# A decoder layer on eight cores: the calls of four engines in another order, and 164 dummy matmuls instead of 64

**Profiler page.** The page is one execution under the profiler, slowest core; times in us unless marked ns, Lnnn a source line. Parts: engine busy times, 40 slices in busy tenths (PEclk is TensorE's granted clock), DMA queues, the critical chain, the costliest instruction groups (busy, mean ns, idle before and its releaser), DMA issues.

```text
span 111.6 us, 2179 instructions; the slowest of 8 cores (110.1 to 111.6 us)
## 1 busy us (share of the span) xinstructions
PE 85.1 (76%) x820; PEld 58.2 (52%) x820; DVE 90.0 (81%) x198; ACT 57.6 (52%) x111; POOL 60.7 (54%) x66
## 2 busy tenths in 40 slices
PE   0419969999998997799999999997568400796760
PEld 0418957667666766376564665753425200466740
DVE  5968297899967999279989898999996959689951
ACT  4001048316885066639987667747771155347530
POOL 5358860005807215763979689892299380794000
PEclk9999999999999999999999999999999955569997
DMA  2898999996000000000000000000000000000011
GB/s 79 231 215 237 270 350 197 290 292 192 22 6 0 0 0 0 0 6 3 3 0 0 6 0 0 6 0 0 0 0 0 0 0 3 6 0 0 0 37 46
DMA packets 2408, 6.95 MB, mean 62 GB/s; under 512 B 268, under 2 KB 492, under 8 KB 2014
## 3 DMA queue, kind: packets, MB, share of 16 engines
q1 hardware_dynamic: 2386, 6.81, 22.1%
q10 hardware_dynamic: 12, 0.02, 0.1%
HBM read 6.59 MB, written 0.23 MB: 61 GB/s over the span
## 4 chain that ended last, share of the span: by engine, by line
PE 50%; DVE 37%; issue 6%; POOL 3%; ACT 2%; POOLq 0%; DVEq 0%
PE scores L1136 9%; PE W L976 5%; PE scores L1130 4%; PE scores L1145 4%; PE scores L1201 3%; DVE negmax L497 3%; DVE den L503 3%; PE HO L1160 2%; PE W L1095 2%; DVE xn L382 2%; DVE raw_w L540 2%; PE scores L1033 2%; DVE b_amax L546 2%; DVE b_sc L511 2%; PE HO L988 2%
## 5 line engine op out<-in xcount | busy, mean ns | idle before, releaser
L278 POOL TENSOR_TENSOR pr<-ex_room,rden 125x896 f32<-125x896 f32 x12 | 20.6, 1745 | 6.6 <-DVE rden L507 4.2
L261 POOL TENSOR_TENSOR w_t<-raw_w,w_inv 128x1024 f32<-128x1024 f32 x6 | 11.6, 1933 | 16.7 <-DVE w_inv L423 14.8
L497 DVE TENSOR_REDUCE negmax<-scores 125x56 bf16<-125x896 f32 x12 | 13.1, 1090 | 4.3 <-PE scores L1136 4.2
L266 POOL TENSOR_TENSOR q_w<-w_r,w_sc 128x1024 bf16<-128x1024 bf16 x6 | 11.4, 1912 | 6.7 <-DVE w_r L429 6.7
L787 ACT ACTIVATE ex_room<-scores 125x896 f32<-125x896 f32 x12 | 11.0, 920 | 6.3 <-PE scores L1145 5.6
L503 DVE TENSOR_REDUCE den<-ex_room 125x56 f32<-125x896 f32 x12 | 12.5, 1069 | 0.4 <-ACT ex_room L787 0.4
L1136 PE MATMUL scores<-qz,kT 64*125 64x224 f32 x96 | 12.3, 375 | 0.0
L1136 PEld LDWEIGHTS scores<-qz,kT 64*125 64x125 f32 x96 | 8.1, 183 | 4.0 <-issue 4.0
L1130 PE MATMUL scores<-bars,identb 125*125 125x448 bf16 x24 | 6.9, 371 | 0.8 <-DVE qz L490 0.8
L1145 PE MATMUL scores<-negmax,identb 125*125 125x448 bf16 x24 | 7.0, 374 | 0.5 <-DVE negmax L497 0.2
L391 DVE TENSOR_REDUCE w_amax<-raw_w 128x128 f32<-128x2048 f32 x3 | 6.8, 2259 | 0.0
(11 more groups left out here) (215 smaller groups left out, 207.6 us busy)
## 6 DMA issues: line engine op xcount, KB each, us to landing
raw_w<-ffn_w SPq DMA_DIRECT2D x3, 1024.0 KB, 14.2
aw<-a_w SPq DMA_DIRECT2D x4, 256.0 KB, 6.4
cw<-c_w SPq DMA_DIRECT2D x4, 256.0 KB, 14.2
ctxT<-ctx_t SPq DMA_DIRECT2D x2, 375.0 KB, 12.8
mask<-mask_t SPq DMA_DIRECT2D x1, 328.1 KB
xs<-x SPq DMA_DIRECT2D x1, 224.0 KB, 3.2
out<-xn SPq DMA_DIRECT2D x2, 112.0 KB, 1.9
w_t<-bias_cols ACTq DMA_DIRECT2D x1, 4.0 KB
```

The lines of the kernel that those rows point to most:

```text
L261: pool.tensor_tensor(blocks(w_t[:, i % 2]), blocks(piece(raw_w, i)), spread(piece_blocks(w_inv, i), WC // BLK), ALU.mult).then_inc(s["w_t" ...
L266: pool.tensor_tensor(blocks(piece(q_w, i)), blocks(w_r[:, i % 2]), spread(piece_blocks(w_sc8, i), WC // BLK), ALU.mult).then_inc(s["w_q"], 1)
L278: pool.tensor_tensor(pr[:, kc, :, q].rearrange("p h t -> p t h"), ex[:, i % 4], rden[:, i].unsqueeze(2).to_broadcast([KP, HALF, H]), ALU.m ...
L497: dve.tensor_reduce(negmax[:, i], scores[0:KP, 2 * r:2 * r + 2, 0:8 * HALF].rearrange("p j (t h) -> p t j h", h=8), AX.XY, ALU.max, negate ...
```

**Starting point.**

| | before |
|---|---|
| time, median of 3 runs | 113.12 us (112.87 to 113.28) |
| the profiled execution's own time | 113.31 us |
| its span, slowest core | 111.6 us (cores 110.1 to 111.6) |
| mean granted TensorE clock, by core | 0.946 to 0.957 |
| busy: PE, DVE, ACT, POOL | 85.1, 90.0, 57.6, 60.7 us |
| chain that ended last, by engine | PE 50%, DVE 37%, issue 6%, POOL 3%, ACT 2% |
| dummy matmuls | 64 |

**Task.**

```python
def _attention(x, Wq, bq, Wk, bk, Wv, bv, Wo, num_heads=16):          # self-attention
    q, k, v = ...                                                     # x @ W.T + b, split into 16 heads of 16
    scores = jnp.einsum('bhqd,bhkd->bhqk', q, k) * scale
    scores = scores.at[:, :, 0, -1].set(NEG)
    scores = scores.at[:, :, -1, 0].set(NEG)
    weights = jax.nn.softmax(scores, axis=-1)
    ...                                                               # weights @ v, heads joined, @ Wo.T
def _L0_xattn_ref(query, key, value, mask, ...):                      # attention over the context
    energy = jnp.einsum('bhqd,bhkd->bhqk', Q, K) / scale
    energy = jnp.where(mask == 0, NEG_INF, energy)
    attention = jax.nn.softmax(energy, axis=1)                        # over the heads
    ...                                                               # attention @ V, heads joined, @ Wo + bo
def fake_quant_nvfp4(x, global_scale):                                # blocks of 16
    amax = jnp.max(jnp.abs(xb), axis=-1, keepdims=True)
    sc = jnp.clip(amax / FP4_MAX * global_scale, 0.0, FP8_MAX)
    sc8 = sc.astype(jnp.float8_e4m3fn).astype(jnp.float32)
    dq = sc8 / global_scale
    a = jnp.clip(jnp.abs(xb) / safe_dq, 0.0, FP4_MAX)
    q = jnp.sign(xb) * _FP4_VALS[jnp.digitize(a, _FP4_MIDS)]
    return (q * dq).reshape(sh)
def nvfp4_linear(x, w, s_in):
    s_w = fp4_global_scale(w)                                         # 448 * 6 / max |w|
    return einsum('bsh,oh->bso', fake_quant_nvfp4(x, s_in), fake_quant_nvfp4(w, s_w))
def _L0_ffn_ref(x, gate_w, up_w, down_w, s_in, s_in_down):
    hidden = jax.nn.silu(nvfp4_linear(x, gate_w, s_in[0])) * nvfp4_linear(x, up_w, s_in[0])
    return nvfp4_linear(hidden, down_w, s_in_down[0])
x = x + _L0_attn_ref(_layernorm(x), ...)
x = x + _L0_xattn_ref(_layernorm(x), ctx_1024, ctx_1024, mask_Bx1xSxS2_if1, ...)
x = x + _L0_ffn_ref(_layernorm(x), ...)
```

**Modification.** Four engines get their calls in another order; no call is added or taken away but those of `keep_warm`. Before, these are 6, 14, 8, 30 and 6 dummy matmuls; after, 8, 2, 90 and 64. The 90 stand between `project(1)` and `inputs_T(1)`, the 64 between `weight_T(5)` and `down(0)`. On GpSimd `weight_product(3)` moves ahead of all `normalise` calls, and `weight_units(5)` and `weight_product(4)` into their midst. On VectorE `weight_top(1, 2)` and `weight_scales(1, 2)` move ahead of `variance(1, 0)`. The parts of the VectorE and ScalarE lists that are left out below are further calls moved by a few places within the same lists.

```diff
@@ -305,27 +305,27 @@
                 weight_product(1)
                 weight_product(2)
                 weight_units(4)
+                weight_product(3)
                 normalise(0)
                 normalise(1)
                 normalise(2)
                 normalise(3)
                 normalise(4)
                 normalise(5)
-                weight_product(3)
+                weight_units(5)
+                weight_product(4)
+                deviation(s["f_var"], s["f_rstd"], 1, 2, slice(0, 1))
                 normalise(6)
                 normalise(7)
-                deviation(s["f_var"], s["f_rstd"], 1, 2, slice(0, 1))
                 normalise(8)
                 normalise(9)
                 normalise(10)
                 normalise(11)
-                weight_units(5)
                 hidden_units(0)
                 deviation(s["f_var"], s["f_rstd"], 2, 2, slice(1, 2))
                 hidden_units(1)
                 hidden_product(0)
                 hidden_product(1)
-                weight_product(4)
                 weight_product(5)
 
             @block.vector
@@ -592,32 +592,34 @@
                 self_queries()
                 weight_amax(0)
                 row_max(0, 0)
-                weight_top(0, 1)
                 row_max(0, 1)
                 row_max(1, 0)
                 row_max(1, 1)
+                weight_top(0, 1)
                 weight_scales(0, 1)
                 weight_amax(1)
                 weight_amax(2)
+                weight_rounded(0)
+                weight_top(1, 2)
+                self_outputs(0)
+                weight_scales(1, 2)
+                weight_clipped(0)
+                self_outputs(1)
+                variance(1, 0)
+                variance(1, 1)
                 masks()
-                weight_rounded(0)
-                self_outputs(0)
-                self_outputs(1)
-                weight_clipped(0)
-                variance(1, 0)
-                weight_top(1, 2)
-                variance(1, 1)
                 cross_inputs(0)
-                weight_scales(1, 2)
+                weight_rounded(1)
                 cross_inputs(1)
-                weight_rounded(1)
+                weight_clipped(1)
                 queries()
-                weight_clipped(1)
                 key_max(0)
+                weight_rounded(2)
                 key_max(1)
+                weight_rounded(3)
+                weight_clipped(2)
+                weight_clipped(3)
                 head_sum(0)
-                weight_rounded(2)
-                weight_clipped(2)
                 key_max(2)
                 key_max(3)
                 head_sum(1)
...
@@ -659,9 +659,9 @@
                 weight_rounded(5)
                 hidden_rounded(0)
                 input_rounded(1)
+                weight_clipped(5)
+                hidden_rounded(1)
                 hidden_clipped(0)
-                hidden_rounded(1)
-                weight_clipped(5)
                 hidden_clipped(1)
                 hidden(2)
                 hidden_amax(2)
...
@@ -832,76 +832,76 @@
                 self_keys()
                 self_queries()
                 self_values()
-                keys(0)
                 maxima(0)
                 self_exp(0, 0)
+                keys(0)
                 maxima(1)
                 self_exp(0, 1)
                 self_exp(1, 0)
                 keys(1)
+                values(0)
                 self_exp(1, 1)
-                values(0)
+                weight_halves(0)
                 self_inverse(0)
-                weight_halves(0)
                 self_inverse(1)
                 values(1)
+                values(2)
+                weight_halves(1)
                 residual(1, 0)
-                weight_halves(1)
...
@@ -1226,42 +1226,42 @@
                 pe.wait_ge(s["still"], 1)
                 constants()
                 self_inputs()
-                keep_warm(6, w1)
+                keep_warm(8, ho)
                 self_projection(0, w0.take("a_qz", 1), s["a_q_ps"])
                 self_projection(1, w1.take("a_kT", 1), s["a_k_ps"])
+                self_value()
                 score_rows(0, 0)
-                self_value()
+                score_rows(0, 1)
+                key(0)
+                score_rows(1, 0)
+                score_rows(1, 1)
+                maxima(0)
                 weight_row(0, 1)
-                score_rows(0, 1)
-                score_rows(1, 0)
-                key(0)
-                maxima(0)
-                score_rows(1, 1)
-                weight_global(0, 1)
                 key(1)
                 score_columns(0, 0)
+                weight_global(0, 1)
+                maxima(1)
                 score_columns(0, 1)
-                maxima(1)
                 value(0)
                 score_columns(1, 0)
                 score_columns(1, 1)
                 self_heads(0)
+                self_heads(1)
+                weight_row(1, 2)
                 self_carry(0)
-                self_heads(1)
+                weight_global(1, 2)
                 value(1)
+                self_carry(1)
                 self_project(0)
-                weight_row(1, 2)
-                self_carry(1)
+                value(2)
                 self_project(1)
-                weight_global(1, 2)
                 key(2)
-                value(2)
+                weight_T(0)
+                inputs(0)
+                keep_warm(2, ho)
+                query(0)
                 key(3)
-                inputs(0)
-                weight_T(0)
-                query(0)
                 inputs(1)
-                keep_warm(14, ho)
                 score(0)
                 score(1)
                 less_max(0)
@@ -1270,51 +1270,50 @@
                 score(2)
                 score(3)
                 less_max(2)
-                carry(0)
+                weight_T(1)
                 less_max(3)
                 score(4)
                 score(5)
                 less_max(4)
-                weight_T(1)
+                carry(0)
                 less_max(5)
                 score(6)
                 score(7)
+                heads(0, 0)
                 less_max(6)
-                heads(0, 0)
+                heads(0, 1)
                 less_max(7)
-                heads(0, 1)
                 score(8)
+                heads(0, 2)
+                less_max(8)
+                project(0)
                 score(9)
-                less_max(8)
-                heads(0, 2)
                 weight_T(2)
                 less_max(9)
-                project(0)
                 score(10)
                 score(11)
+                weight_T(3)
+                inputs_T(0)
                 less_max(10)
-                weight_T(3)
+                carry(1)
                 less_max(11)
                 value(3)
+                gate_up(0)
                 heads(1, 0)
-                inputs_T(0)
-                gate_up(0)
-                carry(1)
                 gate_up(1)
                 heads(1, 1)
                 heads(1, 2)
+                weight_T(4)
                 project(1)
+                keep_warm(90, w0)
                 inputs_T(1)
                 gate_up(2)
                 gate_up(3)
                 hidden_T(0)
                 hidden_T(1)
-                weight_T(4)
-                keep_warm(8, ho)
                 weight_T(5)
-                keep_warm(30, w0)
+                keep_warm(64, w0)
                 down(0)
-                keep_warm(6, w1)
                 hidden_T(2)
                 hidden_T(3)
                 down(1)
```

More of the change, by code:

```diff
@@ L628, in _ @@
                 head_sum(4)
+                head_sum(5)
                 key_max(6)
                 key_max(7)
-                weight_rounded(3)
                 weight_rounded(4)
-                weight_clipped(3)
-                head_sum(5)
                 head_sum(6)
                 key_max(8)
+                head_sum(7)
+                weight_clipped(4)
+                variance(2, 0)
+                head_sum(8)
                 key_max(9)
-                head_sum(7)
-                head_sum(8)
-                variance(2, 0)
+                input_units(0)
+                key_max(10)
+                input_rounded(0)
+                key_max(11)
                 head_sum(9)
[L642 to L646, removed]
                 inverse(9)
                 head_sum(10)
+                head_sum(11)
                 inverse(10)
-                head_sum(11)
                 inverse(11)
                 hidden(0)
+                hidden_amax(0)
                 hidden(1)
-                hidden_amax(0)
                 hidden_amax(1)
@@ L675, in _ @@
                 hidden_rounded(3)
+                hidden_clipped(3)
                 hidden_product(2)
-                hidden_clipped(3)
                 hidden_product(3)
@@ L841, in _ @@
                 keys(1)
+                values(0)
                 self_exp(1, 1)
```

(47 more changed lines are left out.)

**Predicted.** TensorE's wait for VectorE's quantisation and the half clock after it were priced, with VectorE's products and maxima limiting the gain. 1.1 and 0.1 us won, reordering nothing: 113.12 - 1.2 = 111.9 us, between 110.5 and 113.4.

**After the run.**

| | before | after |
|---|---|---|
| time, median of 4 runs each | 113.19 us (112.87 to 113.28) | 114.78 us (114.22 to 115.27) |
| the profiled execution's own time | 113.31 us | 115.27 us |
| spans of its cores | 110.1 to 111.6 us | 110.0 to 111.0 us on seven, 113.5 us on core 6 |
| mean granted clock | 0.946 to 0.957 on all | 1.000 on seven, 0.964 on core 6 |

A forecast was written before the change was run, and what follows sets the result against it.

The forecast's parts named there:

- the step that counted the reordering at nothing: Calls moved outside the late gap, into GpSimd's attention stage and ahead of VectorE's second normalisation: counted as 0 us.
- 90 dummies ahead of the second batch's gate and up products: In TensorE's 6.99 us gap: end near 93.5 us, clock holds; 1.1 us won, plus 0.1 for two transposes.
- moving the weight scales ahead of the second normalisation looks neutral: On VectorE: the earlier weight scales cost and gain nothing, as the engine's total is unchanged.
- The 64 dummies near the end: They take 3.9 us against 1.84, fill a wait for VectorE and should finish in time, with little room.
- GpSimd's 4.21 us of idle takes the two moved calls: In GpSimd's attention stage: the last weight's scaling and fifth product fill the idle almost exactly; no gain counted.
- the way to the slower side: Moved GpSimd calls delay softmax products, holding up exponentials and score banks by about 1.9 us: 113.8 us; slower's chance 0.16.

**Why the prediction was wrong.**

The prediction was 111.9 us, faster; 114.78 us was measured, slower by 1.57%. What failed is the step that counted the reordering at nothing.

**The main cause of the outcome** is the stretch ahead of attention over the context, which the prediction did not price. The change puts VectorE's rounding of the second weight piece ahead of the second normalisation, and leaves 2 dummy matmuls instead of 14 ahead of the first query projection. The rounding runs beside a GpSimd product and takes 2.05 us, where the same operation takes 0.43 with GpSimd idle, so the projection starts late, and TensorE idles for 1.96 us ahead of it. With the rounding put back alone the kernel took 111.46 us: 3.3 us less than the changed kernel, and 1.6% less than the kernel before. The 3.3 us have two parts. One is TensorE's clock. In each of the four executions one to four of the eight cores showed a mean clock of 0.964 or 0.985 where the others had 1.000, and the slowest core sets the time; in the profiled one, a core was at half clock from 44 to 51 us and fell behind by 2.55 us. With 32 dummies there and nothing else changed, all cores kept a clock of 1.000 in the profiled execution, and the time was 113.09 us, 1.69 us less. The other 1.63 us come with the later start, on all cores; 1.40 us of them stand in the traces ahead of the projection. With 14 dummies, the number of before, in place of the 2 and nothing else changed, the time was 113.12 us, and two of ten executions still showed a core at 0.969 or 0.985. With the rounding put back and the 2 dummies left, none of four did. So the fall, as seen in every execution, took both, the early rounding and the cut to 2 dummies; 14 made it rare.

Point by point:

- *90 dummies ahead of the second batch's gate and up products end in time and hold the clock, and 1.2 us are won.* The change did this: the eight products took 1.93 us instead of 3.66, and the stretch from the transposes to the last down product 11.26 instead of 12.62 us on core 1, 1.36 us less. But the clock alone does not give this. The same 90 dummies in the old order changed nothing (113.39 against 113.33 us): 1.96 us of idle stayed behind them, and the clock fell on seven of eight cores ahead of the products or under them; the eighth kept it and gained nothing either. With 120 dummies in the old order the clock held, and the time still did not move (113.26 against 113.28 us): VectorE's block scales then took 1.65 us instead of 0.25, held until the second of two GpSimd weight products ended. In the changed kernel one of these GpSimd products has been moved away, the scales take 0.25 us, and the stretch is shorter. The prediction used this move only to argue that the 64 dummies end in time. What the 90 dummies are worth in the new order was not tried alone, so how the 1.36 us divide between clock and order is open.
- *The reordering counts nothing: moving the weight scales ahead of the second normalisation looks neutral, since VectorE's total is unchanged.* This step failed. The total was nearly unchanged (90.0 us busy before, 89.8 after), but the order within it decides what waits behind a call that GpSimd holds up. The prediction named the scales only; the call that cost 1.63 us is the rounding, which the same change puts ahead of that normalisation. The scales were not moved alone. With the rounding put back, the first query projection of the profiled execution started at 42.89 us on the median core, against 42.56 before and 41.8 to 41.9 in two other profiled executions of the old order: the other moves ahead of it were not quite neutral either.
- *A gain that the prediction left out.* On core 1 the stretch from the second attention projection to the transposes of the quantised input fell from 8.10 to 7.05 us, 1.05 us less. With the 1.36 us behind the transposes it makes the kernel faster than before, at 111.46 us, once the rounding is put back.
- *The cut from 14 to 2 dummies* in this stretch was not weighed at all. Before, TensorE idled for 0.80 us ahead of the first query projection and for 0.79 us ahead of the first scores, with the 14 dummies between the two. The change moves the call ahead of the projection and leaves 2, while the new order leaves 1.96 us of idle behind them.
- *The 64 dummies near the end should finish in time, with little room.* So it was: on core 1 the down product followed them without a gap at 104.45 us, and the transposes behind it still waited 0.37 us for VectorE, until 105.86 us.
- *GpSimd's 4.21 us of idle takes the two moved calls; and, as the way to the slower side, these calls hold up the softmax products by 1.9 us and cost more than the clock gives back.* The idle was not filled: 3.56 to 3.58 us of it stayed, and the two calls ran ahead of it. Five softmax products instead of three now run in one block behind it, and yet the way from the first query projection to the second attention projection stayed at 44.26 against 44.17 us, so this rival is not what made the kernel slower. Starting the block earlier, by moving two inverses on ScalarE ahead (with 32 dummies), cost 2.5 us more, as GpSimd then ran beside VectorE's quantisation.

The measured hold of VectorE agrees with a page: the Trainium skill, "SBUF — State Buffer", section "SBUF: two separate sides", says that VectorE and GpSimd share one pair of ports as an exclusive lock, which the instruction that starts first keeps to its end, for VectorE operations in a two-port mode or, against a GpSimd operation that reads SBUF, with two inputs in SBUF. This case's traces agree: the held calls ended 0.05 to 0.28 us behind the GpSimd product (101.29 against 101.24 us; 43.77 against 43.49 us), while a maximum over blocks (L546) took 0.69 us beside GpSimd and without it.

On the clock the Trainium skill, "TensorE: Matmul & The Clock Gate", section "HAM oscillation — how this bites in real kernels", tells of a kernel that loses it anew in each wait between two bursts of matmuls. The traces here agree that waits are enough: 1.96 us of idle lost the clock on one core of eight in the changed kernel and, behind 90 dummies in the old order, on seven. Shorter waits did no harm in most places (0.29, 0.56, 0.91 and 1.29 us, and 1.50 us ahead of the last weight's transposes in the changed kernel), but one of 1.50 us with one of 0.80 us close behind it lost it on four of eight cores with 120 dummies in the old order.

What stays open: why, of two cores with the same 1.96 us of idle at the same time, one lost its clock and the other did not; and what each of the other moved calls is worth.

**What to carry to other kernels.**

When calls are only reordered, an engine's total says nothing: look at each VectorE call that now stands ahead of an urgent one, and at what GpSimd runs beside it, since here a 0.43 us call took 2.05 us and ended with the GpSimd call. Idle time of GpSimd may be what lets VectorE run, so filling it can cost more than it brings (here 2.5 us). Price dummy matmuls by the idle that is left behind them in that order, in every gap whose number is changed, and on the slowest core: a clock that falls on one core in eight costs as much as on all.

**What the runs showed of the hardware.**

- Some of VectorE's calls stretched to the end of a GpSimd product beside them: 0.43 to 2.05 us (a rounding in 16 bits), 0.25 to 1.65 us (a scalar operation of 64 elements), 0.42 to 1.70 us (a product of two tensors). The normalisation that reads from PSUM took 0.53 us beside GpSimd, as alone, and a maximum over blocks 0.69 us both ways.
- The clock fell with 1.96 us of idle between 2 dummies and the next matmul, on some cores; it fell on seven of eight cores with 1.96 to 1.98 us of idle behind 90 dummies, within 1.3 us after the next matmul had begun; on seven of eight with 2.13 us of idle where the inverses stood earlier, 0.7 to 2.3 us after the next matmul had begun; and on four of eight with 1.50 and then 0.80 us of idle. It held in the profiled executions with 0.29, 0.56, 0.91 and 1.29 us of idle, and on every core of the changed kernel with 1.50 us. On core 6 of the kernel after it came back at about 51 us, after TensorE had been busy from 44.50 us on.
